# Middle attention of a four-layer network: scores held once in SBUF, queries in rows, weights turned by TensorE

## The chip, the cores and the metric

The kernel runs on the 8 cores of one Trainium2 chip. Every core holds one of the two batch elements and computes layers 0 to 2 and the second attention for it in full; only the last part of layer 3 is divided in quarters among the four cores of a batch element. The metric is the device time in microseconds of the slowest core.

## The reference, cut to what matters

The input is two images of 128 channels and 64 x 64 pixels. Four layers follow each other: a neighbourhood attention, a selective scan, a causal attention with a mixture of experts, and a second causal attention with a long convolution. The change concerns the causal attention of layer 2, over the 4096 pixels as tokens of width 128, with one head:

```python
def _L2_attn_ref(query, Wq, Wk, Wv):
    q = jnp.einsum('btd,du->btu', query, Wq)
    k = jnp.einsum('btd,du->btu', query, Wk)
    v = jnp.einsum('btd,du->btu', query, Wv)
    T = v.shape[1]
    scores = jnp.einsum('bqu,bku->bqk', q, k) / jnp.sqrt(jnp.asarray(T, jnp.float32))
    causal = jnp.tril(jnp.ones((T, T), dtype=jnp.float32))
    scores = scores + NEG * (1.0 - causal)
    attn = jax.nn.softmax(scores, axis=-1)
    context = jnp.einsum('bqk,bku->bqu', attn, v)
    return context
...
    t = _to_tokens(x)
    t = t + _L2_attn_ref(_ln_t(t), L2_attn_Wq, L2_attn_Wk, L2_attn_Wv)
    t = t + _L2_ffn_ref(_ln_t(t), L2_ffn_router_w, L2_ffn_router_b, L2_ffn_expert_w, L2_ffn_expert_b)
```

## The kernel before

The stages run one after the other; a stage is a set of programs, one for each engine, whose order is written out by hand and which wait for each other with semaphores. `X` holds the 4096 tokens in SBUF, channels in partitions. The middle attention is the stage `attention_l2` (L879). `project_qkv` (L1148) normalizes the tokens and makes queries, keys and values, each as a high part rounded to a shorter float type and a low part, the rest; a product of two such numbers is three matmuls (high by high, high by low, low by high). During it GpSimd fills three constant tiles.

`causal_attention` (L894) then works on 8 rows of 512 queries (`s`, 0 to 7). Row `s` sees 4(s+1) blocks of 128 keys (`j`), 144 such units in all, of which 32 lie on the diagonal and are narrower. The scores are made twice:

- For the maxima (`maximum`, L958 on TensorE, L1080 on VectorE): tiles with 128 queries in partitions and 512 keys in columns, three matmuls at L955, a causal one of 16 bits at L966 on the diagonal, and one reduction by VectorE at L1085. The maxima of row s+1 are spread over the units of row s (`maxima_at`). At the end of a row VectorE splits the maxima in three 16-bit parts (L1090 to L1095), TensorE turns them (L974), and VectorE puts them in three partitions of `minus_max` (L1099).
- For the weights (`score`, L977): tiles with 128 keys in partitions and 512 queries in columns: three matmuls at L955, one at L982 that subtracts the maximum by a matmul of ones with `minus_max`, and a causal one at L984 on the diagonal.

ScalarE takes the exponential of such a tile twice (L1035 in full, L1036 rounded to the high part). GpSimd subtracts one from the other for the low part (L1063). VectorE adds the full weights of a row up (L1107, L1110), for the denominators. Three units later (`L2_LAG`) TensorE weighs the values: `weigh`, L1002, L1003 and L1005, of which the first waits for the high part and the third for the low part. The column sums of the added weights are one matmul in full precision (`denominators`, L992); ScalarE copies them (L1041), VectorE inverts them (L1120) and multiplies the contexts by them (L1124), and GpSimd adds the product to `X` (L1055).

What other lines the text names: L299, L332 are the layer norm's mean on TensorE and subtraction on VectorE; L2128, L2184, L2064 are the exponential with a sum, the taking of scores with a minimum, and the transposes of layer 0; L2503 is a matmul of the selective scan; L1289, L1300 and L1303 are matmuls of the experts, where the program waits between L1300 and L1303.

Of the kernel before, what the change touches and what calls it, by code (L numbers as in the profile page):

```python
# [25 lines left out]
P = 128  # L26
# [397 lines left out]
MAX_LAG, MAX_RATE = 8, 1.25  # L424
HEADS_LAG, HEADS_AFTER_MAXIMA, SPREAD_RING = 7, 2, 2
# [450 lines left out]
L2_MAX, L2_EXP, L2_W, L2_LAG = 2, 2, 4, 3  # L876


def attention_l2(nc, k, dram, X):  # L879
    with ExitStack() as c:  # L880
        m = Memory(nc, c)
        w = k["l2_w"]
        XN = m.sb("l2_xn", [P, TOK])
# [3 lines left out]
        minus_max, ones = m.sb("l2_minus_max", [P, T], BF16), m.sb("l2_ones", [P, P], BF16)  # L887
        ones32 = m.sb("l2_ones32", [P, P])
        for b in range(BATCH):
            project_qkv(nc, k, f"l2p{b}", b, X, XN, w, q, kk, v, minus_max, ones, ones32)  # L890
            causal_attention(nc, k, f"l2s{b}", 1.0 / T ** 0.5, q, kk, v, minus_max, ones, ones32, X[:, b * T:(b + 1) * T])


def causal_attention(nc, k, tag, scale, q, kk, v, minus_max, ones, ones32, x):  # L894

    with ExitStack() as c:
        m = Memory(nc, c)
        max_ps, exp_ps = m.ps(f"{tag}_max_ps", [P, L2_MAX, CH]), m.ps(f"{tag}_exp_ps", [P, L2_EXP, CH])
        out_ps, acc_ps = m.ps(f"{tag}_out_ps", [P, 2, CH]), m.ps(f"{tag}_acc_ps", [P, CH])
        turn_ps = m.ps(f"{tag}_turn_ps", [P, 2 * CH], BF16)  # L900
        full = m.sb(f"{tag}_full", [P, L2_W, CH])
        high, low = m.sb(f"{tag}_high", [P, L2_W, CH], F32R), m.sb(f"{tag}_low", [P, L2_W, CH], F32R)
        acc, den = m.sb(f"{tag}_acc", [P, 2, CH]), m.sb(f"{tag}_den", [P, CH])
        recip, scaled = m.sb(f"{tag}_recip", [P, CH]), m.sb(f"{tag}_scaled", [P, CH])
        part_max = m.sb(f"{tag}_part_max", [P, SB, NSB])
        minus, rest = m.sb(f"{tag}_minus", [P, SB]), m.sb(f"{tag}_rest", [P, SB])
        parts = m.sb(f"{tag}_parts", [P, SB, 32], BF16)
        names = ("max_ready", "reduced", "step", "split", "turned", "placed", "exp_ready", "weighted", "high_made",
                 "low_made", "summed", "used", "acc_copied", "den_ready", "den_copied", "inverted", "scaled_made", "added")
        (max_ready, reduced, step, split, turned, placed, exp_ready, weighted, high_made, low_made, summed, used,  # L910
         acc_copied, den_ready, den_copied, inverted, scaled_made, added) = (m.sem(f"{tag}_{n}") for n in names)
        block = c.enter_context(nc.Block())

# [4 lines left out]
        def blocks_to(s):  # L918
            return SB * s * (s + 1) // 2
# [4 lines left out]
        def slot(s, j):  # L924

            return blocks_to(s) + j + max(0, s - 1) + (1 if s and j >= DEN_AT else 0)

        def den_slot(s):
            return slot(s + 1, DEN_AT) - 1 if s + 1 < NSB else blocks_to(NSB) + NSB - 1

        DEN_AT = 4

        def maxima_at(s, j):

            if s + 1 == NSB:
                return range(0)
            chunks, steps = SB * (s + 2), SB * (s + 1) - 2
            return range(chunks * j // steps, chunks * (j + 1) // steps) if j < steps else range(0)

        def exp_free(eng, place):  # L940

            before = place - L2_EXP
            if before < 0:
                return
            for s in range(NSB):
                if den_slot(s) == before:
                    eng.wait_ge(den_copied, s + 1)
                    return
            eng.wait_ge(high_made, before + 1 - sum(den_slot(s) < before for s in range(NSB)))

        @block.tensor
        def _(pe):
            def product(out, left, rows, right, cols):
                for n, (i, j) in enumerate(((0, 0), (0, 1), (1, 0))):
                    mm = pe.matmul(out, left[i][:, rows], right[j][:, cols], start=(n == 0), stop=(n == 2), skip_group_check=True)  # L955
                return mm

            def maximum(s, n):  # L958
                g = blocks_to(s) + n
                t, ck = n // (s + 1), n % (s + 1)  # L960
                width = (t + 1) * P if ck == s else CH
                bank = max_ps[:, g % L2_MAX, :]
                need(pe, reduced, g + 1 - L2_MAX)
                mm = product(bank[:, 0:width], q, slice((SB * s + t) * P, (SB * s + t + 1) * P), kk, slice(ck * CH, ck * CH + width))
                if ck == s:
                    mm = pe.matmul(bank[:, t * P:width], k["ident16"][:, :], k["causal16"][:, :], start=False, stop=True,  # L966
                                   skip_group_check=True)
                mm.then_inc(max_ready, 1)

            def turn(s):  # L970
                pe.wait_ge(split, s + 1)
                need(pe, placed, s)
                for t in range(SB):
                    mm = pe.transpose(turn_ps[96:128, t * P:(t + 1) * P], parts[:, t, :], k["ident16"][:, :])  # L974
                mm.then_inc(turned, 1)

            def score(s, j):  # L977
                place, q0 = slot(s, j), first_query(s, j)
                bank, cols = exp_ps[:, place % L2_EXP, :], slice(s * CH + q0, (s + 1) * CH)
                exp_free(pe, place)  # L980
                product(bank[:, q0:CH], kk, slice(j * P, (j + 1) * P), q, cols)
                mm = pe.matmul(bank[:, q0:CH], ones[:, :], minus_max[:, cols], start=False, stop=True, skip_group_check=True)  # L982
                if j >= SB * s:
                    mm = pe.matmul(bank[:, q0:q0 + P], k["ident16"][:, :], k["causalT16"][:, :], start=False, stop=True,  # L984
                                   skip_group_check=True)
                mm.then_inc(exp_ready, 1)

            def denominators(s):
                place = den_slot(s)
                exp_free(pe, place)  # L990
                pe.wait_ge(acc_copied, s + 1)
                pe.matmul(exp_ps[:, place % L2_EXP, :], ones32[:, :], acc[:, s % 2, :], start=True, stop=True)\  # L992
                  .then_inc(den_ready, 1)

            def weigh(s, j):
                g, q0 = blocks_to(s) + j, first_query(s, j)
                at = g % L2_W
# [10 lines left out]
            for n in range(SB):  # L1008
                maximum(0, n)
# [1794 lines left out]
```

## Time and profile before

| what | us |
|---|---|
| median of 3 runs | 2821.54 |
| the three runs | 2809.87, 2821.54, 2985.11 |
| the profiled execution | 2829.38 |
| its span, slowest core | 2827.6 |
| spans of the 8 cores | 2790.4 to 2827.6 |

A profile is one execution, taken on the slowest core. The span goes from its first to its last instruction, and all times in the views count from the span's start. PE is TensorE's matmuls, PEld its weight loads, DVE VectorE, ACT ScalarE, POOL GpSimd. The granted clock is a share of TensorE's 2.4 GHz; its lower level is 0.50. The durations of matmuls overlap, because their ends are modelled: the distance between two starts tells what one costs.

### The profile page before, as it was taken

The numbers are of one execution on the slowest core, as the hardware profiler recorded it, in microseconds if no ns is written. First come the engines' busy times: TensorE is split into PE (matmuls) and PEld (weight loads), VectorE is DVE, ScalarE is ACT, GpSimd is POOL, SyncE is SP. The second block draws the span as 40 slices with busy tenths as digits, with TensorE's granted clock in tenths as the row PEclk, the third lists the DMA queues.
The fourth block names the chain that finished last, engine by engine and source line by source line (L and its number), as shares of the span: only waits on it lengthen the run. The fifth ranks groups of instructions, "written<-read, shape, count | busy, mean of one in ns | idle before, by whom it ended". The sixth has DMA issues, their size and how long they took to land. (4 is left out here: it accounts for less than half of the span.)

```text
span 2827.6 us, 38988 instructions; the slowest of 8 cores (2790.4 to 2827.6 us)
## 1 busy us (share of the span) xinstructions
PE 2435.0 (86%) x13273; PEld 1304.0 (46%) x13273; DVE 2048.8 (72%) x3694; ACT 1467.6 (52%) x2611; POOL 983.7 (35%) x747
## 2 busy tenths in 40 slices
PE   4989957878888688999978789999999999976998
PEld 3767722333333246777756333333333333323675
DVE  5767765999999966666556568778888887645443
ACT  4867744555555442444520225646666676633653
POOL 2233223887788833455654420000000000021442
PEclk9999977898888998999989759989999999997889
DMA  3000001222222200000000330001001000125442
GB/s 106 2 2 2 2 24 53 79 79 83 92 81 84 79 3 1 1 1 1 1 9 1 71 116 32 4 5 53 6 12 48 5 3 5 31 90 177 136 140 63
DMA packets 61465, 126.17 MB, mean 45 GB/s; under 512 B 11004, under 2 KB 39012, under 8 KB 55588
## 3 DMA queue, kind: packets, MB, share of 16 engines
q1 hardware_dynamic: 60548, 112.99, 12.9%
q0 software_dynamic: 720, 10.68, 1.0%
q8 instruction: 108, 1.77, 0.3%
q14 instruction: 89, 0.73, 0.1%
HBM read 96.97 MB, written 23.27 MB: 43 GB/s over the span
## 5 line engine op out<-in xcount | busy, mean ns | idle before, releaser
L829 DVE TENSOR_REDUCE l3s_part_max<-l3s_max_ps 128x1 f32<-128x512 f32 (+3 forms) x1152 | 674.1, 640 | 190.6 <-PE l3s_max_ps L723 127.7
L813 ACT ACTIVATE l3s_weights<-l3s_exp_ps 128x1024 f32<-128x1024 f32 (+1 forms) x576 | 517.9, 953 | 377.7 <-PE l3s_exp_ps L695 234.5
L2503 PE MATMUL ss_y_ps<-ss_hc,ident 128*128 128x512 f32 x512 | 279.1, 673 | 64.6 <-DVE ss_hc L2684 32.8
L2624 POOL TENSOR_TENSOR ss_drive<-ss_dx,ss_b_row 128x1024 f32<-128x1024 f32 x128 | 316.4, 2490 | 15.9 <-DVE ss_h L2674 15.3
L2674 DVE TENSOR_TENSOR_SCAN ss_h<-ss_decay,ss_state,ss_drive 128x512 f32<-128x512 f32 x256 | 312.8, 1263 | 0.2
L746 PE MATMUL l3s_out_ps<-l3s_weights,l_v_all 128*32 128x512 f32 (+3 forms) x2304 | 304.6, 591 | 0.0
L601 POOL TENSOR_TENSOR l_part<-l_q,l_k 128x512 f32<-128x512 f32 x8 | 10.2, 1269 | 843.7 <-DMA l_k<-l_ctx 843.7
L2567 ACT ACTIVATE ss_decay<-ss_delta,mb_a 128x512 f32<-128x512 f32 x256 | 176.4, 691 | 238.0 <-DVE ss_h L2674 237.9
L723 PE MATMUL l3s_max_ps<-l_k,l_q 48*128 48x512 f32 (+3 forms) x576 | 199.9, 503 | 43.2 <-DMA l_k<-l_part 21.7
L1063 POOL TENSOR_TENSOR l2s_low<-l2s_full,l2s_high 128x512 fp32r<-128x512 f32 (+2 forms) x144 | 171.8, 1196 | 185.2 <-ACT l2s_high L1036 168.4
L723 PE MATMUL l3s_max_ps<-l_part 48*128 48x512 f32 (+3 forms) x576 | 184.0, 467 | 15.9 <-DVE l3s_part_max L829 10.9
L2503 PEld LDWEIGHTS ss_y_ps<-ss_hc,ident 128*128 128x128 f32 x512 | 102.7, 210 | 195.1 <-issue 87.9
L723 PEld LDWEIGHTS l3s_max_ps<-l_k,l_q 48*128 48x128 f32 x576 | 88.3, 201 | 206.0 <-DVE l3s_part_max L829 158.5
L1035 ACT ACTIVATE l2s_full<-l2s_exp_ps 128x512 f32<-128x512 f32 (+2 forms) x144 | 81.0, 562 | 194.9 <-PE l2s_exp_ps L982 144.0
L2128 ACT ACTIVATE na_prob<-na_neg,na_low 128x330 f32<-128x330 f32 x256 | 143.7, 562 | 62.7 <-DVE na_low L2184 62.7
L1866 DVE TENSOR_TENSOR lf_w_low<-lf_w_ps,lf_w_high 128x512 bf16<-128x512 f32 x128 | 87.1, 691 | 112.9 <-ACT lf_w_high L1854 112.3
L1085 DVE TENSOR_REDUCE l2s_part_max<-l2s_max_ps 128x1 f32<-128x512 f32 (+2 forms) x144 | 92.0, 645 | 101.9 <-PE l2s_max_ps L955 90.4
L723 PEld LDWEIGHTS l3s_max_ps<-l_part 48*128 48x128 f32 x576 | 79.3, 187 | 182.5 <-DVE l3s_part_max L829 157.3
L2184 DVE CUSTOM_DVE_ANT_0 na_neg<-na_s_ps,na_table 128x330 f32<-128x330 f32 x256 | 113.0, 498 | 68.1 <-PE na_s_ps L2056 67.8
L1783 PE MATMUL lf_w_ps<-lf_toep,lf_u 128*128 128x512 f32 x384 | 142.6, 491 | 14.7 <-DMA lf_u<-stu_u_freq 12.1
L1768 POOL TENSOR_TENSOR lf_toep<-stu_toep_raw,lf_toep 128x544 fp32r<-128x544 f32 x64 | 86.3, 1349 | 150.9 <-ACT lf_toep L1839 150.9
L955 PE MATMUL l2s_max_ps<-l_k,l_q 128*128 128x512 f32 (+3 forms) x432 | 130.0, 424 | 7.0 <-DVE l2s_part_max L1085 4.2
(382 smaller groups left out, 4796.0 us busy)
## 6 DMA issues: line engine op xcount, KB each, us to landing
ss_b_row<-ss_rows_dram SPq DMA_DIRECT2D x32, 1024.0 KB, 4.8
stu_toep_raw<-stu_spectra SPq DMA_DIRECT2D x128, 136.0 KB, 3.2
ss_c_row<-ss_rows_dram SPq DMA_DIRECT2D x40, 256.0 KB, 4.8
l_qk<-l_part POOLq DMA_DIRECT2D x4, 2048.0 KB
stu_u_freq<-ot_u_hat SPq DMA_DIRECT2D x32, 256.0 KB, 4.0
lf_u<-stu_u_freq SPq DMA_DIRECT2D x32, 256.0 KB, 3.3
l_ctx<-l3s_out SPq DMA_DIRECT2D x128, 34.0 KB
l_part<-l_qk SPq DMA_DIRECT2D x32, 128.0 KB
```

The lines of the kernel that those rows point to most:

```text
L723: mm = pe.matmul(max_ps[:, g % M_RING, 0:width], q[p % 2][r:r + QROWS, (SB * s + t) * P:(SB * s + t + 1) * P], kk[p % 2][u][r:r + QROWS, c ...
L746: mm = pe.matmul(out_ps[r:r + 32, q0:CH], v_all[:, at:at + 32], weights[:, e % PW_RING, u, q0:CH], start=(j < 2), stop=(j >= SB * s + SB - ...
L813: act.activation(weights[:, e % PW_RING, :, q0:CH], exp_ps[:, e % E_RING, :, q0:CH], ACT.Exp, scale=scale)\
L829: dve.tensor_reduce(part_max[:, u, t, ck:ck + 1], max_ps[:, g % M_RING, 0:width], AX, ALU.max).then_inc(reduced, 1)
L955: mm = pe.matmul(out, left[i][:, rows], right[j][:, cols], start=(n == 0), stop=(n == 2), skip_group_check=True)
L1063: pool.tensor_tensor(low[:, g % L2_W, q0:CH], full[:, g % L2_W, q0:CH], high[:, g % L2_W, q0:CH].bitcast(F32), ALU.subtract).then_inc(low_ ...
L1783: mm = pe.matmul(w_ps[:, g % W_BANKS, :], u[:, un, f, par, :], toep[tn][:, s % T_RING, :, late:late + OWN_R * NK], start=(un + tn == 0), s ...
L2128: act.activation(prob[:, g % PROB_RING, :], neg[:, h, :], ACT.Exp, scale=-1.0, bias=low[:, h:h + 1], accum_out=total[:, t % RING, h:h + 1] ...
L2503: mm = pe.matmul(y_ps[:, half, :], k["ident"][:, :], hc[:, g % HC_RING, half, :], start=(n == 0), stop=(n == NST - 1), skip_group_check=True)
L2567: act.activation(decay[:, s % A_RING, :], delta[:, g // NST % 2, half, :], ACT.Exp, scale=a[:, half, g % NST:g % NST + 1])\
L2624: pool.tensor_tensor(drive[:, g % U_RING, :, :], dx[:, c % 2, :, :], row, ALU.mult).then_inc(S["driven"], 1)
L2674: dve.tensor_tensor_scan(h[:, g % H_RING, half, :], decay[:, s % A_RING, :], drive[:, g % U_RING, half, :], state[:, g % NST, half:half + ...
```

## The change

Rows of queries and units stay. Each score tile (128 queries in partitions, up to 512 keys in columns) is made once. VectorE takes it out of PSUM with one operation that adds zero, scales, writes the tile to `prob` in SBUF and gives its maximum. `prob` has 36 places of 512 columns. When all tiles of a row are there, ScalarE exponentiates each in place, with minus the maximum as bias and the sum as a second result. TensorE turns 128 x 128 blocks of `prob` by four transposes for a unit; ScalarE copies the turned tile as the high part, and VectorE makes the low part. The weighing is the one of before. The denominators come from ScalarE's sums: VectorE adds them up, inverts them and multiplies them into an identity matrix, and a matmul of ones spreads the inverses over all partitions. PSUM is divided in 3 banks for scores and denominators, 3 for turned tiles and 2 for the contexts. GpSimd keeps only its additions to `X`.

In which step score tiles are made is listed ahead by `tiles_before`: a count of tiles for each unit, at a rate of up to 1.5 tiles in a unit, so that a row is there 5 units before its first exponential and no more than 36 places are taken. The fills of `ones` and `minus_max` in `project_qkv` go.

```diff
+L2_SCORES, L2_SLOTS, L2_TURNED, L2_LAG = 3, 36, 3, 3
+L2_AHEAD, L2_RATE = 5, 1.5
+
+def tiles_before():
+    tiles = score_tiles()
+    ends = [sum(tile[0] <= s for tile in tiles) for s in range(NSB)]
+    counts, after = [], 0
+    for u in range(NBLK - 1, -2, -1):
+        block = tiles[min(u + L2_AHEAD + 2, NBLK - 1)][0]
+        after = max(ends[block], after - L2_RATE)
+        counts.append(min(int(np.ceil(after)), L2_SLOTS + SB * ((u + 1) // SB)))
+    return counts[::-1]
...
+        def bank_free(eng, place):
+            if place >= L2_SCORES:
+                kind, n = places[place - L2_SCORES]
+                eng.wait_ge(reduced if kind == "tile" else den_copied, n + 1)
...
         @block.tensor
         def _(pe):
...
+            def scores(n):
+                s, ck, t = tiles[n]
+                wide = width(n)
+                bank_free(pe, places.index(("tile", n)))
...
+                for i, (a, b) in enumerate(((0, 0), (0, 1), (1, 0))):
+                    mm = pe.matmul(out, q[a][:, rows], kk[b][:, cols], start=(i == 0), stop=(i == 2), skip_group_check=True)
...
+            def turn(u):
+                s, j = units[u]
+                first = first_query(s, j) // P
+                need(pe, low_made, u + 1 - L2_TURNED)
+                for t in range(first, SB):
+                    n = units_to(s) + j // SB * SB + t
+                    pe.wait_ge(exped, n + 1)
+                    mm = pe.transpose(turned_ps[:, u % L2_TURNED, t * P:(t + 1) * P],
+                                      prob[:, n % L2_SLOTS, j % SB * P:(j % SB + 1) * P], k["ident"][:, :])
                 mm.then_inc(turned, 1)
...
+            def weigh(u):
...
+                pe.wait_ge(high_made, u + 1)
                 pe.matmul(out, v[0][:, j, :], high[:, at, q0:CH], start=(j == 0), stop=False, skip_group_check=True)
                 pe.matmul(out, v[1][:, j, :], high[:, at, q0:CH], start=False, stop=False, skip_group_check=True)
+                pe.wait_ge(low_made, u + 1)
...
+            def denominators(s):
+                bank_free(pe, places.index(("den", s)))
+                pe.wait_ge(spread_made, s + 1)
+                pe.matmul(score_ps[:, bank_of(("den", s)), :], ones32[:, :], row[:, :, :].rearrange("p t q -> p (t q)"), start=True, stop=True)\
+                  .then_inc(den_ready, 1)
+
+            pe.wait_ge(preset, 2)
+            for n in made_at(-1):
+                scores(n)
+            for u in range(NBLK + L2_LAG):
+                if u < NBLK:
+                    turn(u)
+                    if units[u][0] and units[u][1] == DEN_AT:
+                        denominators(units[u][0] - 1)
+                    for n in made_at(u):
+                        scores(n)
+                if u >= L2_LAG:
+                    weigh(u - L2_LAG)
             denominators(NSB - 1)
 
         @block.scalar
         def _(act):
+            def exponents(n):
+                s, ck, t = tiles[n]
+                at = prob[:, n % L2_SLOTS, 0:width(n)]
+                act.wait_ge(shifted, s + 1)
+                need(act, totaled, s - 1)
+                act.activation(at, at, ACT.Exp, bias=minus[:, s % 2, t:t + 1], accum_out=sums[:, s % 2, t, ck:ck + 1]).then_inc(exped, 1)
+
+            def copy_high(u):
+                q0 = first_query(*units[u])
+                act.wait_ge(turned, u + 1)
+                need(act, used, u + 1 - L2_TURNED)
+                act.activation(high[:, u % L2_TURNED, q0:CH], turned_ps[:, u % L2_TURNED, q0:CH], ACT.Copy).then_inc(high_made, 1)
...
+            for u in range(NBLK):
+                copy_high(u)
+                if units[u][0] and units[u][1] == DEN_AT:
+                    copy_den(units[u][0] - 1)
+                while done <= u + L2_AHEAD and done < NBLK:
+                    exponents(done)
+                    done += 1
...
         @block.vector
         def _(dve):
+            def take(n):
+                s, ck, t = tiles[n]
+                wide = width(n)
+                dve.wait_ge(scored, n + 1)
+                if n >= L2_SLOTS:
+                    dve.wait_ge(turned, SB * ((n - L2_SLOTS) // SB + 1))
+                dve.tensor_tensor_reduce(prob[:, n % L2_SLOTS, 0:wide], score_ps[:, bank_of(("tile", n)), 0:wide],
+                                         zero[:, :].to_broadcast([P, wide]), scale, NOTHING, ALU.add, ALU.max,
+                                         part_max[:, s % 2, t, ck:ck + 1]).then_inc(reduced, 1)
+                if ck == s and t == SB - 1:
...
+            def make_low(u):
+                q0, at = first_query(*units[u]), u % L2_TURNED
+                dve.wait_ge(high_made, u + 1)
+                dve.tensor_tensor(low[:, at, q0:CH], turned_ps[:, at, q0:CH], high[:, at, q0:CH].bitcast(F32), ALU.subtract)\
+                   .then_inc(low_made, 1)
+
+            def spread_inverses(s):
+                dve.wait_ge(exped, units_to(s + 1))
+                need(dve, added, s)
+                dve.tensor_reduce(total[:, :], sums[:, s % 2, :, 0:s + 1], AX, ALU.add).then_inc(totaled, 1)
+                dve.wait_ge(totaled, s + 1)
+                dve.reciprocal(total[:, :], total[:, :]).then_inc(inverted, 1)
+                dve.wait_ge(inverted, s + 1)
+                dve.tensor_tensor(row[:, :, :], k["ident"][:, :].unsqueeze(1).to_broadcast([P, SB, P]),
+                                  total[:, :].unsqueeze(2).to_broadcast([P, SB, P]), ALU.mult).then_inc(spread_made, 1)
...
+            for u in range(NBLK + 2):
+                if u < NBLK:
+                    for n in made_at(u):
+                        take(n)
+                if u >= 2:
+                    make_low(u - 2)
+                if u < NBLK and units[u][0]:
+                    s, j = units[u]
+                    if j == 0:
+                        spread_inverses(s - 1)
+                    if j == DEN_AT + 4:
                         emit(s - 1)
...
-        @block.gpsimd
-        def _(pool):
-            for a, value in ((ones, 1.0), (minus_max, 0.0), (ones32, 1.0)):
-                pool.memset(a[:, :], value)
```

## Rows read from the trace of the kernel before

**Rows 1.** The page, busy time and instructions of each engine over the span.
```profile
PE 2435.0 (86%) x13273; PEld 1304.0 (46%) x13273; DVE 2048.8 (72%) x3694; ACT 1467.6 (52%) x2611; POOL 983.7 (35%) x747
```

**Rows 2.** By tile: durations ns min/median/max, then first and last start.
```profile
L955 PEld LDWEIGHTS l2s_max_ps<-l_k,l_q x432: 186/189/354, 1058.6 to 1354.5; 128*128 128x128 f32 x144
...
L1124 DVE TENSOR_TENSOR l2s_scaled<-l2s_out_ps,l2s_recip x8: 690/691/692, 1102.9 to 1417.4; 128x512 f32<-128x512 f32 x8
```

**Rows 3.** Windows: length; PE, PEld, DVE, ACT, POOL busy; granted clock; DMA.
```profile
1058.50:1070.00 11.50, 8.81 (x32) 5.94 (x32) 4.17 (x13) 1.09 (x2) 0.80 (x1) 0.56 0.00 1
...
1200.00:1360.00 160.00, 156.35 (x723) 115.57 (x722) 104.89 (x172) 68.01 (x132) 83.50 (x69) 1.00 0.00 1
```

**Rows 4.** Groups of the stage: busy us, mean ns | idle before, releaser.
```profile
L1085 DVE TENSOR_REDUCE l2s_part_max<-l2s_max_ps 128x1 f32<-128x512 f32 (+2 forms) x144 | 92.0, 645 | 101.9 <-PE l2s_max_ps L955 90.4 <-PE l2s_max_ps L966 10.8
...
L1110 DVE TENSOR_TENSOR l2s_acc_ps<-l2s_acc_ps,l2s_full 128x512 f32<-128x512 f32 (+2 forms) x136 | 87.9, 646 | 24.3 <-ACT l2s_full L1035 22.6
...
L1035 ACT ACTIVATE l2s_full<-l2s_exp_ps 128x512 f32<-128x512 f32 (+2 forms) x144 | 81.0, 562 | 194.9 <-PE l2s_exp_ps L982 144.0 <-PE l2s_exp_ps L984 51.0
```

**Rows 5.** Timeline, PE and ACT, last row of queries: start us, duration us.
```profile
1396.41 0.39 PE L982 MATMUL l2s_exp_ps<-l_minus_max,l_ones 128*128 128x512 bf16 x1
...
1397.32 0.86 PE L955 MATMUL l2s_exp_ps<-l_q,l_k 128*128 128x512 f32 x3
1398.03 0.39 PE L982 MATMUL l2s_exp_ps<-l_minus_max,l_ones 128*128 128x512 bf16 x1
...
1396.84 0.60 ACT L1035 ACTIVATE l2s_full<-l2s_exp_ps 128x512 f32<-128x512 f32 x1 [0.53 <-PE l2s_exp_ps L982]
1397.33 0.59 ACT L1036 ACTIVATE l2s_high<-l2s_exp_ps 128x512 fp32r<-128x512 f32 x1
```

**Rows 6.** Timeline, layer 0: ScalarE, VectorE and TensorE.
```profile
300.67 0.56 ACT L2128 ACTIVATE na_prob<-na_neg,na_low 128x330 f32<-128x330 f32 x1
...
301.23 0.56 ACT L2128 ACTIVATE na_prob<-na_neg,na_low 128x330 f32<-128x330 f32 x1
...
300.04 0.50 DVE L2184 CUSTOM_DVE_ANT_0 na_neg<-na_s_ps,na_table 128x330 f32<-128x330 f32 x1
...
300.46 0.50 DVE L2184 CUSTOM_DVE_ANT_0 na_neg<-na_s_ps,na_table 128x330 f32<-128x330 f32 x1
...
302.05 0.87 PE L2064 MATMUL na_t_ps<-ident,na_prob 128*110 128x128 f32 x6
```

**Rows 7.** Timeline, experts, TensorE: two groups of matmuls with a wait between.
```profile
1470.53 0.48 PE L1300 MATMUL moe_flat_ps<-moe_gate_t,moe_eb 64*128 64x128 f32 x2
1470.94 0.71 PE L1303 MATMUL moe_flat_ps<-ident,moe_quarter 128*128 128x128 f32 x4
1471.41 1.64 PE L1289 MATMUL moe_expert_ps<-moe_ew_part,moe_x_part 128*128 128x512 f32 x6
```

**Rows 8.** Timeline: one handover from TensorE to VectorE, one back.
```profile
1243.80 0.40 PE L1002 MATMUL l2s_out_ps<-l2s_high,l_v 128*128 128x512 f32 x1
...
1244.00 0.69 DVE L1085 TENSOR_REDUCE l2s_part_max<-l2s_max_ps 128x1 f32<-128x512 f32 x1 [1.86 <-PE l2s_max_ps L955]
...
1020.71 0.69 DVE L332 TENSOR_TENSOR l_xn<-X,l2p_ln_mean 128x512 f32<-128x512 f32 x1 [7.25 <-PE l2p_ln_mean L299]
...
1021.45 0.28 PEld L299 LDWEIGHTS l2p_ln_mean<-X,mean_w 128*128 128x128 f32 x1 [0.65 <-DVE l_xn L332]
```

**Rows 9.** Timeline, TensorE in layer 1 and in the experts: idle time before.
```profile
975.50 1.98 PE L2503 MATMUL ss_y_ps<-ss_hc,ident 128*128 128x512 f32 x4 [1.26 <-DVE ss_hc L2684]
...
1464.14 2.93 PE L1289 MATMUL moe_expert_ps<-moe_ew_part,moe_x_part 128*128 128x512 f32 x6 [3.02 <-DVE moe_scaled L1407]
```

**Rows 10.** Windows around those, and of layer 0; columns as in rows 3.
```profile
300.00:340.00 40.00, 39.43 (x487) 30.75 (x487) 30.42 (x123) 32.93 (x106) 8.08 (x26) 1.00 0.01 2
970.00:1000.00 30.00, 21.11 (x47) 7.75 (x46) 30.00 (x27) 14.80 (x30) 29.95 (x13) 1.00 0.17 61
...
1462.00:1468.00 6.00, 3.86 (x9) 2.60 (x10) 3.27 (x6) 0.00 (x0) 2.66 (x2) 0.55 0.00 0
```

More of the change, by code:

```diff
@@ L894, in causal_attention @@
-def causal_attention(nc, k, tag, scale, q, kk, v, minus_max, ones, ones32, x):
+        with ExitStack() as c2:
+            XN = Memory(nc, c2).sb("l2_xn", [P, TOK])
+            project_qkv(nc, k, "l2p", 0, X, XN, k["l2_w"], q, kk, v)
+        causal_attention(nc, k, "l2s", 1.0 / T ** 0.5, q, kk, v, X)
+def causal_attention(nc, k, tag, scale, q, kk, v, x):
     with ExitStack() as c:
         m = Memory(nc, c)
[L898 to L911, printed above, removed]
@@ L912, in causal_attention @@
         block = c.enter_context(nc.Block())
+        tiles, before = score_tiles(), tiles_before()
+        units = [(s, j) for s in range(NSB) for j in range(SB * (s + 1))]
         def need(eng, sem, count):
@@ L940, in exp_free, with width, made_at @@
[L940 to L949, printed above, removed]
+        def width(n):
+            s, ck, t = tiles[n]
+            return (t + 1) * P if ck == s else CH
+        def made_at(u):
+            return range(before[u], before[u + 1]) if u >= 0 else range(before[0])
@@ new lines, in causal_attention @@
+        DEN_AT = 1
+        places = []
+        for u in range(-1, NBLK):
+            if u > 0 and units[u][0] and units[u][1] == DEN_AT:
+                places.append(("den", units[u][0] - 1))
+            places += [("tile", n) for n in made_at(u)]
+        places.append(("den", NSB - 1))
+        def bank_free(eng, place):
+            if place >= L2_SCORES:
+                kind, n = places[place - L2_SCORES]
+                eng.wait_ge(reduced if kind == "tile" else den_copied, n + 1)
@@ L951, in _, with bank_of @@
+        def bank_of(entry):
+            return places.index(entry) % L2_SCORES
         @block.tensor
         def _(pe):
[L953 to L964, printed above, removed]
-                if ck == s:
-                    mm = pe.matmul(bank[:, t * P:width], k["ident16"][:, :], k["causal16"][:, :], start=False, stop=True,
-                                   skip_group_check=True)
-                mm.then_inc(max_ready, 1)
@@ L970, in turn @@
[L970 to L974, printed above, removed]
-                mm.then_inc(turned, 1)
[L977 to L986, printed above, removed]
@@ L1051, in _ @@
         def _(pool):
[L1052 removed]
+            pool.memset(zero[:, :], 0.0).then_inc(preset, 1)
+            pool.memset(ones32[:, :], 1.0).then_inc(preset, 1)
+            for s in range(NSB):
                 pool.wait_ge(scaled_made, s + 1)
                 at = slice(s * CH, (s + 1) * CH)
[L1055 to L1066 removed]
```

178 lines of the change are left out of this document (39 added, 139 removed).

## The prediction

> **What bounds the kernel now.** I read the page first: TensorE is the busiest engine of the span, 86%, VectorE next with 72% [rows 1]. That is a mean over six layers, so I went to the stage that the change touches. The tiles of the middle attention give its bounds: its first weight load is at 1058.6, its last division of a context row starts at 1417.4 and lasts 0.69, so the attention takes 359.5 us of the span [rows 2]. Everything outside keeps its instructions, but for three fills by GpSimd in the projection ahead of it, for which nobody waits. The stretches of the stage come next [rows 3]: from 1200 to 1360 TensorE is busy 156.35 of 160 us at a granted clock of 1.00 (2.4 GHz) with 723 matmuls, one in 0.22 us. There it is the bound. The first 11.5 us ran at 0.56, near the lower level of 1.2 GHz. The groups of the stage show what the others do for each of the 144 units of 128 keys by 512 queries: VectorE one maximum and one addition, 0.65 us each, ScalarE two exponentials of 0.56 [rows 4]. In the last row of queries (a row is 512 of them), where no maxima are left, the chain is 7 matmuls in 1.62 us (1396.41 to 1398.03); three of them take 0.71 (1397.32 to 1398.03), so 0.23 each [rows 5]. A full unit with its maximum has 10 of them, 2.3 us.
>
> **The change on TensorE.** Scores are no longer made twice: 3 score matmuls and the one that subtracts the maximum go, and 4 transposes come. Their price: six transposes of the first layer take 0.87 with the end of the last one [rows 6]. Four matmuls of 128 columns in the experts take 0.71, while the next starts after 0.47, so such an end is 0.24, and a transpose is (0.87 - 0.24) / 6, 0.11 to 0.12 [rows 6, 7]. Four are 0.48. But here each transpose has a wait of its own. Bounds: no cost, since the 7 long matmuls of [rows 5] keep their 0.23 with two such waits among them; or that of L1300 to L1303, where a pair with a wait behind it takes 0.41 and a pair without 0.235, so 0.18 each [rows 7]. I take 0.03, nearer to the first since each transpose's data has long been there: a turn of 0.60, with bounds of 0.43 and 1.20. A full unit is then 6 x 0.23 + 0.60 = 1.97 us of TensorE in place of 2.3.
>
> **On VectorE and ScalarE.** The taking of a score tile (add zero, scale, write, maximum) is the form that the first layer runs on 330 columns: 0.50 us, the next one 0.42 after it, its accumulator read between [rows 6]. At 512 columns VectorE's operations last 0.69 [rows 8], so 0.61 from start to start; the upper bound is 0.69 + 0.09, without overlap. The low part, which GpSimd made, is 0.69 more. ScalarE: one exponential with a sum and a pointer as bias, 0.56 from start to start at 330 columns [rows 6], between 0.56 and 0.87 at 512; I take 0.70, and 0.49 for the copy (1396.84 to 1397.33) [rows 5]: 1.19. By totals TensorE would still be the bound, and it would gain.
>
> **The wait that the order makes.** The ring of turned tiles has three places. So turn(u) waits for low_made of unit u-3. VectorE makes that low part in its step u-1, behind the tiles that step u-1 takes, and those wait for scores that TensorE issues in its own step u-1, after turn(u-1). Behind the waiting transpose TensorE holds the next scores and the weighing of u-3; VectorE's next tile waits for those scores. That is a closed loop: turn, scores, take, low, turn. The weighing (three matmuls, 0.684 at 0.228 each, as long as the scores of a tile) lies inside it, beside the take. Handovers: VectorE started 0.20 after the matmul behind its last one had started (1243.80 to 1244.00), TensorE's load 0.05 after VectorE's end (1021.40 to 1021.45) [rows 8]. A step with k tiles costs 0.60 + 0.68k + 0.20 + 0.61 + 0.69 + 0.05 = 2.15 + 0.68k: 2.83 for one, 3.52 for two. (Tiles come 0.68 apart, more than the 0.61 of a take, so TensorE sets their pace.)
>
> How many tiles each step has is the planner's list, counted out by its own rule (rate 1.5, 5 ahead, 36 slots): 15 tiles before the first turn; then of 144 steps 60 with none (28 scattered, 32 in the last row), 44 with one, 37 with two, one with three, two with four. That is 84 steps with 129 tiles: 84 x 2.15 + 129 x 0.684 = 268.8 us. A step without a tile is TensorE's 0.60 + 0.68 = 1.28, with ScalarE's 1.19 close behind: 55 x 1.28 and five narrow ones at the end of 0.9: 75 us. In the last row that beats 1.62 by 0.3 a unit.
>
> The rest, each worked from the same prices. Narrow tiles on the diagonal give back about 12: 24 score tiles by 0.2 (a mean of 5/8 width, a causal matmul more), their takes by 0.1, 15 narrow turns and lows by 0.33. At each new row of queries the inverses (three VectorE operations, about 1.1) hold up the denominator's matmul by 0.6, and that matmul itself, which before did not stand in a loop, lasts 0.9: 7 times 1.5, with the small reduction some 11. The first 15 tiles: 12, since the first 4 us or so run at the lower clock, as in [rows 3]. The end (low, inverses, denominators, copy, product): 5. What I cost at nothing: the inverses and products of VectorE otherwise lie in the 1.5 us in which it waits for scores; without that gap they would cost 1.1 and 0.7 per row, 14 in all. No DMA is issued by either version.
>
> Sum: 268.8 + 75 - 12 + 11 + 12 + 5 = 359.8, against 359.5: what the engines save, the loop takes back. The profiled execution took 2829.4 (span 2827.6); the median of the runs is 2821.5, so I predict 2822.
>
> **The clock.** In the loop TensorE stands still some 0.9 us in each step. In the second layer it stood still for 1.26 ahead of such bursts, again and again, and in the experts once for 3.02 [rows 9]; the granted clock was 1.00 over 30 us of the first, and 0.55 over 1462 to 1468 around the second [rows 10]. I take the full clock. A quarter of the stage at half clock would add about 50 (a quarter of rival 3's price).
>
> The first layer turns its weights in the same way, and its stretch 300 to 340 ran at 1.00 [rows 10]. The Trainium skill (TensorE: Matmul & The Clock Gate, "Part 4: PE-mode transpose") says that for such transposes the full clock did not come on. By that rule the stage would take rival 3's time; the trace does not agree, with its 1.00, as far as a layer can tell in which other matmuls stand between the transposes.
>
> **Rivals.**
> 1. The ring's wait is covered, and TensorE's own work sets the stage: 6 sets of 67,584 columns at 0.23 per 512 are 182, 528 transposes 79 (at 0.15), causal and denominators 9, start and end 17: 287, so about 73 less, 2749. For it: TensorE has the most work and was full before. Against it: the order of VectorE's queue, read above; low(u-3) can't come before the take of step u-1.
> 2. Slower: the waits between the transposes keep the next weights from loading, at the place and price of L1300 to L1303. The turn is then 1.20: 84 x 0.6 + 55 x 0.6 = 83 more, 2905. It decides from about 0.25 per transpose, where 2% is reached. For it: the pair of [rows 7] shows it each time. Against: there the wait follows a load of 64 rows, another form.
> 3. Half clock throughout: a step is 1.0 + 1.37k + 0.20 + 1.30 + 0.05, one without tiles 2.4: 84 x 2.55 + 129 x 1.37 + 137 and some 25 for the rest make 553, so 193 more, 3015. For it: the stage's own start ran at 0.56 [rows 3]. Against it: the first layer, with transposes among its matmuls, ran at 1.00, and so did a stretch with gaps of 1.26 [rows 10].
> That the scores are still made twice can't be: the second set is gone from the code.
>
> **How the numbers follow.** The forecast has 0.73, rival 1 0.15, rival 2 0.08, rival 3 0.04. About 2% (56 us) is what a measurement of this kernel tells from no change. The unknown prices alone (a turn of 0.43 to 1.20, a take without overlap +14, an exponential of 0.87 up to +5, part of the stage at half clock) reach from -19 (84 x 0.17 and 55 x 0.09) to beyond the 2%. Leaving out rival 1's far half and the two slow rivals, the range is 2755 to 2870. Faster by over 2%: 0.15; within: 0.73; slower: 0.12.
>
> **What would show it.** Right: the attention again lasts 345 to 375 us; a step with one tile takes 2.7 to 2.9 and one with two 3.4 to 3.6, with TensorE waiting about 0.9 for VectorE's low part ahead of a turn; in the last row of queries 1.2 to 1.35 a unit; a clock near 1.00 behind the first few microseconds; TensorE's share of the stage falls. Wrong: TensorE without a gap ahead of its turns and a stage below 300 (rival 1); transposes 0.25 apart or more (rival 2); a clock of 0.5 in the stage (rival 3).

## The result, and the profile after

The changed kernel took 2791.4 us (median of 4 runs, 2785.5 to 2793.9) beside 2840.1 for the kernel before; the ratio of their runs is 0.9887, with a 95% interval of 0.9852 to 0.9922. It became faster by 1.1%, about 32 us, where no change was forecast. Runs in which the cores of a die ran clearly longer at a lower granted clock are left out of every ratio here, but not out of the medians; milder cases stay in both.

The page after, first its head and then the busy time of each engine over the span (to be read beside [rows 1]); the profiled execution itself took 2793.85 us:

```profile
span 2792.1 us, 38931 instructions; the slowest of 8 cores (2773.4 to 2792.1 us)
...
PE 2356.4 (84%) x13161; PEld 1248.3 (45%) x13161; DVE 2015.0 (72%) x3797; ACT 1494.1 (54%) x2755; POOL 809.7 (29%) x602
```

TensorE's 2356 us have come down by 79, VectorE's by 34, GpSimd's by 174. That is much more than the time has moved, so the stage is looked at by itself. Its first weight load and its last product, by tile (duration in ns: least, median, most; then first and last start), answer to [rows 2]:

```profile
L974 PEld LDWEIGHTS l2s_score_ps<-l_k,l_q x432: 186/188/353, 1057.0 to 1349.2; 128*128 128x128 f32 x144
```

```profile
L1100 DVE TENSOR_TENSOR l2s_row<-l2s_out_ps,l2s_row x8: 678/679/690, 1092.3 to 1398.5; 128x512 f32<-128x512 f32 x8
```

From 1057.0 to 1398.5 and 0.7 more: 342.2 us, where 359.5 were before and 359.8 were forecast. The same stage in windows (length, then busy time of PE, PEld, DVE, ACT and POOL, granted clock, DMA), beside [rows 3]:

```profile
1057.00:1070.00 13.00, 12.97 (x62) 10.20 (x63) 9.10 (x33) 3.22 (x10) 0.00 (x0) 0.87 0.00 1
1200.00:1360.00 160.00, 129.18 (x668) 95.33 (x669) 87.63 (x216) 80.76 (x200) 2.60 (x2) 1.00 0.00 1
1360.00:1392.00 32.00, 30.63 (x180) 24.31 (x179) 18.63 (x28) 30.94 (x79) 1.29 (x1) 1.00 0.01 2
```

The granted clock is 0.87 in the first 13 us (before, 0.56 over the first 11.5) and 1.00 behind them. In the middle TensorE is now busy 129 of 160 us (156 before): it waits. What it waits for, from 1070 to 1396 us (total us, times, longest):

```profile
PE l2s_turned_ps L987 <- DVE l2s_low L1083: 56.2, 81, 1.4
PE l2s_score_ps L1007 <- DVE l2s_row L1093: 2.7, 6, 0.5
```

So 81 times it stands ahead of a turn until VectorE has made a low part, 0.69 us each: the wait that the prediction had named, with some 0.9. One turn of the loop in the timeline, first a step with one tile (1083.67 to 1086.38), then one with two (to 1089.83):

```profile
1083.67 0.62 PE L987 MATMUL l2s_turned_ps<-ident,l2s_prob 128*128 128x128 f32 x4
...
1084.05 0.94 PE L974 MATMUL l2s_score_ps<-l_k,l_q 128*128 128x512 f32 x3
...
1084.83 0.39 PE L998 MATMUL l2s_out_ps<-l2s_high,l_v 128*128 128x512 f32 x1
...
1085.03 0.69 DVE L1072 CUSTOM_DVE_ANT_0 l2s_prob<-l2s_score_ps,l2s_zero 128x512 f32<-128x512 f32 x1 [1.60 <-PE l2s_score_ps L974]
...
1085.64 0.69 DVE L1083 TENSOR_TENSOR l2s_low<-l2s_turned_ps,l2s_high 128x512 fp32r<-128x512 f32 x1
...
1086.38 0.66 PE L987 MATMUL l2s_turned_ps<-ident,l2s_prob 128*128 128x128 f32 x4 [0.72 <-DVE l2s_low L1083]
...
1089.83 0.44 PE L987 MATMUL l2s_turned_ps<-ident,l2s_prob 128*128 128x128 f32 x2 [0.71 <-DVE l2s_low L1083]
```

The reader follows it along the starts: turn 1083.67, scores 1084.05, take 1085.03, low part 1085.64, its end and the next turn 1086.38. The step is 0.38 + 0.98 + 0.61 + 0.74 = 2.71 us. The weighing (1084.83) lies beside the take, and behind it TensorE is idle. Taken over the starts of all 144 turns of this core, the 44 steps with one tile have a median of 2.75 us, the 37 with two 3.44, the one with three 4.07, the two with four 4.6: some 2.07 us for any step with tiles, and 0.684 for each tile. The 59 steps without tiles between two turns have a median of 1.14.

TensorE's transposes and weight loads, by group (busy us, mean ns of one, then the idle time before them):

```profile
L987 PE MATMUL l2s_turned_ps<-ident,l2s_prob 128*128 128x128 f32 x528 | 88.6, 283 | 58.5 <-DVE l2s_low L1083 56.2 <-ACT l2s_prob L1031 1.7
...
L974 PEld LDWEIGHTS l2s_score_ps<-l_k,l_q 128*128 128x128 f32 x432 | 74.3, 193 | 15.3 <-POOL l2s_ones L1058 3.0 <-issue 2.9
...
L987 PEld LDWEIGHTS l2s_turned_ps<-ident,l2s_prob 128*128 128x128 f32 x528 | 60.2, 140 | 101.0 <-DVE l2s_low L1083 88.5 <-ACT l2s_prob L1031 5.1
```

A transpose is shown with 283 ns, but the four of a turn start 0.11 apart: the duration is not the distance to the next. Its weight load is 140 ns; that of a score is 193.

The last row of queries, where no scores are left (ScalarE between TensorE's lines), answers to [rows 5]:

```profile
1370.01 0.60 PE L987 MATMUL l2s_turned_ps<-ident,l2s_prob 128*128 128x128 f32 x4
...
1370.36 0.48 PE L998 MATMUL l2s_out_ps<-l2s_high,l_v 128*128 128x512 f32 x1
1370.38 0.59 ACT L1037 ACTIVATE l2s_high<-l2s_turned_ps 128x512 fp32r<-128x512 f32 x1
...
1370.85 0.72 ACT L1031 ACTIVATE l2s_prob<-l2s_prob,l2s_minus 128x512 f32<-128x512 f32 x1
...
1371.14 0.91 PE L987 MATMUL l2s_turned_ps<-ident,l2s_prob 128*128 128x128 f32 x4
...
1371.56 0.60 ACT L1037 ACTIVATE l2s_high<-l2s_turned_ps 128x512 fp32r<-128x512 f32 x1
1371.72 0.14 PEld L987 LDWEIGHTS l2s_turned_ps<-ident,l2s_prob 128*128 128x128 f32 x1 [0.33 <-ACT l2s_prob L1031]
```

ScalarE copies (1370.38), exponentiates (1370.85) and copies again (1371.56): 1.18 us a unit, and its turn at 1371.14 has to let its last weights wait 0.33 for an exponential of L1031. Three units of 1.14 and one of 1.44 make 1.21 on average. TensorE needs 1.14; ScalarE sets the pace here.

### The profile page after: what moved, and what is told of

Read it like the earlier page. It is cut to its first block and busy times, and to the rows that moved or that the text cites. A ratio compares the mean times of both kernels' runs of the same rounds, so it can differ in the third digit from the quotient of the medians.

```text
span 2792.1 us, 38931 instructions; the slowest of 8 cores (2773.4 to 2792.1 us)
## 1 busy us (share of the span) xinstructions
PE 2356.4 (84%) x13161; PEld 1248.3 (45%) x13161; DVE 2015.0 (72%) x3797; ACT 1494.1 (54%) x2755; POOL 809.7 (29%) x602
## 5 line engine op out<-in xcount | busy, mean ns | idle before, releaser
L1072 DVE CUSTOM_DVE_ANT_0 l2s_prob<-l2s_score_ps,l2s_zero 128x512 f32<-128x512 f32 (+2 forms) x144 | 92.9, 647 | 124.2 <-PE l2s_score_ps L974 96.7
L1037 ACT ACTIVATE l2s_high<-l2s_turned_ps 128x512 fp32r<-128x512 f32 (+2 forms) x144 | 80.7, 561 | 157.2 <-PE l2s_out_ps L1001 152.0
L1751 PE MATMUL lf_w_ps<-lf_toep,lf_u 128*128 128x512 f32 x384 | 131.5, 459 | 14.3 <-DMA lf_u<-stu_u_freq 10.4
L987 PE MATMUL l2s_turned_ps<-ident,l2s_prob 128*128 128x128 f32 x528 | 88.6, 283 | 58.5 <-DVE l2s_low L1083 56.2
L2576 POOL TENSOR_TENSOR ss_hc<-ss_h,ss_c_row 128x1024 f32<-128x1024 f32 x40 | 100.4, 2509 | 80.3 <-DVE ss_h L2642 80.3
```

Source lines behind the costliest of these rows:

```text
L1751: mm = pe.matmul(w_ps[:, g % W_BANKS, :], u[:, un, f, par, :], toep[tn][:, s % T_RING, :, late:late + OWN_R * NK], start=(un + tn == 0), s ...
L2576: pool.tensor_tensor(hc[:, g % HC_RING, :, :], h[:, g % H_RING, :, :], row, ALU.mult).then_inc(S["pool_weighed"], 1)
```

## The experiments

The attention stage of each run is given below from the start of its first score matmul to the start of its last product, on the same core. On this measure the kernel before has 358.7 to 358.8 us on four cores (the other four come up below), the changed kernel 341.2 to 341.5 on all eight. The eight cores of each experiment agree on it within 0.4 us, so that it is far sharper than the time of the program.

**The low part first.**

```diff
+                if u >= 2:
+                    make_low(u - 2)
                 if u < NBLK:
                     for n in made_at(u):
                         take(n)
-                if u >= 2:
-                    make_low(u - 2)
```

> VectorE makes the low part of unit u-2 ahead of the takes of step u instead of behind them; nothing else moves. Theory L (a closed loop sets the stage: a turn waits for the low part of three units before, and that stands behind the takes of the step before, so each step with tiles pays some 2.07 us beside 0.684 us for each tile): the low part no longer waits for scores, a step costs TensorE's own work, 0.41 + 0.68 k + 0.70 us, that is 1.8 us with one tile (measured now 2.75) and 2.5 us with two (3.44); 44, 37 and 3 steps and 59 without tiles of 1.14 make 247 us, with the start, the end and the row boundaries some 272 us for the stage (now 342.2), and about 2720 us for the program, if the clock stays granted in full. Theory C beside it (dense TensorE work on many cores brings the granted 0.81 level): two or more cores show 0.81 in the stage and take 300 to 320 us there, the program about 2750 to 2765 us. Rival W (TensorE's own work with its turns, or ScalarE's copies and exponentials, already fills the steps): stage and program unchanged, 342 and 2791 us.

The stage took 273.3 us, the program's ratio to the kernel before was 0.9682 (0.9635 to 0.9728), its profiled execution 2715.4. One operation on VectorE moved, and 68 us went. The waits of TensorE over the stage, and then two of its steps:

```profile
PE l2s_score_ps L1007 <- DVE l2s_row L1093: 6.1, 7, 0.9
...
PE l2s_turned_ps L987 <- DVE l2s_low L1083: 1.0, 3, 0.5
```

```profile
1166.19 0.60 PE L987 MATMUL l2s_turned_ps<-ident,l2s_prob 128*128 128x128 f32 x4
...
1168.01 0.39 PE L998 MATMUL l2s_out_ps<-l2s_high,l_v 128*128 128x512 f32 x1
...
1168.70 0.60 PE L987 MATMUL l2s_turned_ps<-ident,l2s_prob 128*128 128x128 f32 x4
...
1170.54 0.60 PE L987 MATMUL l2s_turned_ps<-ident,l2s_prob 128*128 128x128 f32 x4
```

The wait for low parts is 1.0 us in all, where it was 56.2. A step with two tiles is 2.51 (1166.19 to 1168.70), one with one 1.84 (to 1170.54). Over all turns the 84 steps with tiles sum to 187.4 us against 256.2; those without did not move (69.8 and 69.3). Theory L holds with its numbers, and the rival W is gone. Theory C did not come about in this execution, the one of this version whose stage can be seen: the clock did not fall in a stage that is now nearly full:

```profile
1070.00:1330.00 260.00, 250.12 (x1381) 200.74 (x1379) 182.32 (x439) 172.71 (x432) 9.08 (x7) 1.00 0.00 1
```

**A fourth turned tile**, which opens the same loop at another place:

```diff
-L2_SCORES, L2_SLOTS, L2_TURNED, L2_LAG = 3, 36, 3, 3
+L2_SCORES, L2_SLOTS, L2_TURNED, L2_LAG = 2, 36, 4, 3
...
-        high, low = m.sb(f"{tag}_high", [P, L2_TURNED, CH], F32R), m.sb(f"{tag}_low", [P, L2_TURNED, CH], F32R)
+        high, low = m.sb(f"{tag}_high", [P, 3, CH], F32R), m.sb(f"{tag}_low", [P, 3, CH], F32R)
```

> Four turned tiles in the ring instead of three, two score banks instead of three (the eight banks allow no more); the high and low parts keep their rings of three. Theory L: a turn waits for the low part of four units before, made a step earlier, so the loop closes over two steps and is covered: 1.8 us for a step with one tile, 2.5 to 2.8 with two (where the second bank comes round sooner), stage 265 to 285 us, program 2715 to 2735 us. Theory C: as in the run with the low part first, 300 to 320 us on the cores that show 0.81. Rival W: unchanged, 342 and 2791 us; a rival B (score banks are what is short): longer than 342 us.

282.4 us on all cores, ratio 0.9722 (0.9663 to 0.9782). Steps with one tile 1.85, with two 2.51; the step of a row's denominators and the next one 3.8 and 3.2, where with the low part first they were 3.5 and 2.5. The waits of TensorE over the stage:

```profile
PE l2s_score_ps L1007 <- DVE l2s_row L1093: 8.1, 7, 1.3
PE l2s_score_ps L974 <- ACT l2s_row L1041: 4.0, 5, 0.8
```

No turn waits for a low part any more. The second line is where two score banks are short: a score matmul waits until ScalarE has copied the denominators out of PSUM, a wait that is not among the matmuls' with the low part first and three banks. VectorE's order is the changed kernel's, so it is the ring's wait, not the order as such, that cost the time.

**The same tiles in fewer steps.**

```diff
-L2_AHEAD, L2_RATE = 5, 1.5
+L2_AHEAD, L2_RATE = 5, 3
...
+                if units[u][0] and units[u][1] == DEN_AT:
+                    copy_den(units[u][0] - 1)
                 copy_high(u)
-                if units[u][0] and units[u][1] == DEN_AT:
-                    copy_den(units[u][0] - 1)
```

> The planner may place three tiles in a step instead of one and a half: 46 steps with 132 tiles and 98 without, where there are 84 with 129 and 60 without (ScalarE copies the denominators ahead of the high part of the same step, which three tiles in a step require). The same work, only in fewer steps. Theory L (a fixed 2.07 us for each step with tiles, beside 0.684 us for each tile, and 1.14 us for a step without): 95.2 + 90.3 + 111.7 = 297 us against 173.9 + 88.2 + 68.4 = 330.5, so the stage goes from 342 to some 309 us, the program to some 2758 us. Rival W (TensorE's own work sets the steps): 342 us unchanged, or longer by the uneven steps. Theory C: 1.00 granted throughout or nearly, since gaps remain.

The stage took 312.3 us, 29 less than the changed kernel, of 33 expected: the loop stays closed, but fewer steps pay its fixed part. The program gained less, 2771 to 2779 us, with a ratio of 0.9856 (0.9796 to 0.9916). What is missing lies behind the stage: from its last product to the end of the span core 7, the slowest, needs 1407 us, core 2 needs 1379, and the slowest core of the changed kernel 1394. Two windows of core 2 in the attention of layer 3, and the same two of core 7:

```profile
1600.00:1650.00 50.00, 45.11 (x279) 19.81 (x277) 42.47 (x79) 26.18 (x32) 12.66 (x4) 0.95 0.13 38
1650.00:1700.00 50.00, 46.23 (x291) 18.68 (x288) 43.25 (x78) 28.94 (x34) 0.00 (x0) 0.97 0.12 37
```

```profile
1600.00:1650.00 50.00, 48.22 (x194) 19.11 (x192) 30.52 (x59) 18.58 (x22) 17.48 (x5) 0.50 0.18 54
1650.00:1700.00 50.00, 47.65 (x251) 18.73 (x250) 37.59 (x68) 24.15 (x29) 0.00 (x0) 0.77 0.08 26
```

Core 7 ran at first at the lower level (0.50) while core 2 had 0.95, and came through with 194 matmuls in place of 279. Why one core's clock rises later there was not tried.

**The kernel before, once more**, unchanged.

> The kernel before once more, unchanged. Theory C (part of the measured gain is the granted clock: in the profiled execution four cores ran part of this stage at 0.81 and took 375.6 us, four took 358.7 at 0.97 to 0.98, and two cores ran the long filter at 0.81 and took 209 to 214 us against 194): again some cores show 0.81 in the stage or in the filter, not of need the same ones, with 370 to 380 us and 205 to 215 us there, program 2810 to 2845 us. Rival O (the profiled execution was an odd one): all cores 358 to 360 us in the stage and 194 us in the filter, and the program at about 2800 us.

In this profiled execution rival O came out: 358.7 to 359.1 us on all eight cores, 193.5 to 198.1 in the filter (the long convolution of layer 3, from its first to its last operation on PSUM), 2807.4 us. In the profiled execution that the prediction started from, four cores had been slower. Core 0 there, over 50 us of the stage, then core 2 in the same 50 us:

```profile
core 0 of [0, 1, 2, 3, 4, 5, 6, 7], span 2815.7 us
1130.00:1180.00 50.00, 46.84 (x227) 34.89 (x229) 33.23 (x60) 19.37 (x40) 22.23 (x20) 1.00 0.00 1
```

```profile
core 2 of [0, 1, 2, 3, 4, 5, 6, 7], span 2818.4 us
1130.00:1180.00 50.00, 48.58 (x204) 36.47 (x203) 30.45 (x50) 17.57 (x35) 21.08 (x18) 0.81 0.00 0
```

Core 2 ran at 0.81 and did 204 matmuls where core 0 did 227. Cores 2 to 5 took 375.5 to 376.0 us for the stage; and cores 0 and 1 took 214.0 and 208.9 in the long filter, where the others needed 194 to 195. In the repeat core 4 has 0.98 over 160 us of the stage:

```profile
1100.00:1260.00 160.00, 150.42 (x685) 111.43 (x698) 107.72 (x178) 63.76 (x124) 77.98 (x66) 0.98 0.00 1
```

**One wait for each turn in place of four.**

```diff
+                pe.wait_ge(exped, units_to(s) + j // SB * SB + SB)
                 for t in range(first, SB):
                     n = units_to(s) + j // SB * SB + t
-                    pe.wait_ge(exped, n + 1)
```

> One wait for ScalarE's exponentials ahead of each turn, on the last of its four tiles, instead of one wait ahead of each of its transposes. Theory F (the waits inside a turn cost nothing, as the 0.41 us from the start of a turn to the first score matmul say): the stage stays at 340 to 343 us and the program within 5 us of the changed kernel. Rival V (the prediction's 0.03 us a wait is there, and the transposes are shorter than priced): three waits fewer in 144 turns, 144 x 3 x 0.03 = 13 us, stage 328 us. Rival H of the prediction in its weak form (waits hold back the weight loads of the next transpose): stage down by more than 13 us.

None of them (rival H is the prediction's rival 2): 346.5 us, 5 more than the changed kernel; ratio 0.9963 (0.992 to 1.0006). Steps with one tile (2.75) and two (3.44) did not move at all, so four waits in a row cost nothing there that one would save. Those without tiles rose from 69.3 to 75.0 us. In the last row two turns of TensorE, and what ScalarE and VectorE do between them, show why:

```profile
1385.87 0.60 PE L987 MATMUL l2s_turned_ps<-ident,l2s_prob 128*128 128x128 f32 x4
...
1386.71 0.73 ACT L1031 ACTIVATE l2s_prob<-l2s_prob,l2s_minus 128x512 f32<-128x512 f32 x1
...
1386.86 0.69 DVE L1083 TENSOR_TENSOR l2s_low<-l2s_turned_ps,l2s_high 128x512 fp32r<-128x512 f32 x1 [0.50 <-ACT l2s_high L1037]
1387.32 0.20 ACT L1031 ACTIVATION_READ_ACCUMULATOR l2s_prob<-l2s_prob,l2s_minus 128x1 f32 x1
...
1387.67 0.63 PE L987 MATMUL l2s_turned_ps<-ident,l2s_prob 128*128 128x128 f32 x4 [0.51 <-DVE l2s_low L1083]
```

The second turn is the first of a new group of four tiles. ScalarE's newest exponential (1386.71) has its sum read out until 1387.52, and the turn starts behind it; three transposes that could have started wait with the fourth. The profile names a low part as the releaser, since that ended last (1387.55), but it is that of the unit just turned, and this turn needs one of two units earlier: a releaser is inferred, and here the order of the code corrects it. Such a turn comes 1.80 after the one before, in place of 1.44 in the changed kernel. One wait ahead of each transpose is worth 5 us to the change.

**Each transpose issued twice.**

```diff
-                    mm = pe.transpose(turned_ps[:, u % L2_TURNED, t * P:(t + 1) * P],
+                    for _ in range(2):
+                        mm = pe.transpose(turned_ps[:, u % L2_TURNED, t * P:(t + 1) * P],
```

> Each transpose of the middle attention is issued twice into the same place; 528 transposes more, nothing else. It prices a transpose where it stands. Theory L (turns lie in the loop in steps with tiles, and on TensorE's full queue in the others, so all of them are on the path) with 0.10 us each: 528 x 0.10 = 53 us, stage 394 us, program 2844 us. With the prediction's 0.12 plus a wait of 0.03 each: 79 us, stage 420 us. Rival S (turns stand beside VectorE's work and have slack): stage below 360 us.

391.0 to 391.2 us, 49.6 more than the changed kernel: 49.6 / 528 = 0.094 us for a transpose on average. In steps with one tile it is 0.11 (3.19 against 2.75, for four), in the last row less, as ScalarE's pace had left room there. Nearly all of them are on the path, below the prediction's 0.15; only the steps in which the denominators are made did not move (3.88 with and without). Two turns of its last row, then the stage by group and in a window:

```profile
1400.16 1.03 PE L988 MATMUL l2s_turned_ps<-ident,l2s_prob 128*128 128x128 f32 x8
...
1401.72 1.03 PE L988 MATMUL l2s_turned_ps<-ident,l2s_prob 128*128 128x128 f32 x8
```

```profile
L988 PE MATMUL l2s_turned_ps<-ident,l2s_prob 128*128 128x128 f32 x1056 | 143.3, 277 | 56.6 <-DVE l2s_low L1084 56.5
```

```profile
1070.00:1440.00 370.00, 313.29 (x1870) 248.55 (x1869) 177.90 (x429) 173.91 (x423) 9.02 (x7) 1.00 0.00 1
```

A unit of that row is 1.56 us, where it was 1.21. With 1056 of them among 1870 matmuls the clock stayed at 1.00.

**The changed kernel, once more**, unchanged.

> The changed kernel once more beside the kernel before, in more rounds. If the change's own worth is what the stage shows between two undisturbed executions (358.8 against 341.4 us on all cores, 17.4 us) and the rest of the first comparison was granted clock in the runs of before: before at 2805 to 2812 us, the changed kernel at 2786 to 2795, ratio 0.993 to 0.995. If the 32 us are the change's own: ratio 0.988 to 0.990.

The ratio was 0.9921 (0.9887 to 0.9956), medians 2794.3 and 2817.4; the stage 341.4 to 341.5 on all cores. The 17.4 us of the stage are 17.4 / 2811 = 0.6%, a ratio of 0.9938, which lies inside this interval and just outside that of the first comparison. The ratio itself lies between the two that were expected, 0.988 to 0.990 and 0.993 to 0.995, and decides nothing. What decides is the mean granted clock of each core over a run, which is on record for the changed kernel's runs of both comparisons and for the kernel before from its repeats on. Twelve executions of the kernel before have no core below 0.924, and their mean is 2809.0 us; eight of the changed kernel have none, and theirs is 2791.4. These 17.6 us agree with the 17.4 of the stage, so that is what the change itself is worth. In this profiled execution it was the changed kernel that met the lower clock: its cores 0 and 1 took 211.2 and 213.1 us in the filter, the others 192 to 195. Core 0, then core 2, over the same 100 us of the filter:

```profile
2640.00:2740.00 100.00, 100.00 (x378) 69.96 (x384) 43.48 (x64) 56.33 (x98) 42.63 (x33) 0.83 0.50 130
```

```profile
2640.00:2740.00 100.00, 100.00 (x434) 69.04 (x432) 48.01 (x72) 62.00 (x111) 48.16 (x36) 1.00 0.58 143
```

**The low part first, and the denominators one unit later.** `DEN_AT = 2` in place of 1, on top of the first experiment.

> The low part first on VectorE, and a row's denominators made one unit later (third unit of the next row instead of its second). With the low part first TensorE waited 6.1 us in 7 places for the spread inverses ahead of the denominators. Theory L now has TensorE's own work as the bound: these 6.1 us go, stage 267 to 268 us after 273.3, program 5 to 6 us under the run with the low part first. Rival R (the wait only moves to another instruction, VectorE being late by then with spreads and takes): stage 273 us as before.

269.4 us, 3.9 less of the 6.1 expected: the first step of the pair falls from 3.5 to 1.65, but the next two come to 3.0 and 2.9 in place of 2.5 and 1.85, so a part of the wait moved (rival R, for a third): TensorE's score matmuls now wait 3.9 us in 5 places for ScalarE's copy of the denominators (L1041), which they did not with the low part first alone. Profiled execution 2707.5, ratio 0.9635 (0.9592 to 0.9678): the fastest version here, 3.6% faster than the kernel before and some 2.9% faster than the change as it was made (0.9635 / 0.9921).

## Why the prediction was wrong

The loop was read rightly. What failed is a term of its sum, the turn at 0.60 us: it took 0.41, so the loop did not take back what the engines save, and the stage became 17 us shorter where none were forecast. The starting point of 2822 was partly a matter of clock.

- **The loop** (turn, scores, take, low, turn) is there as read: TensorE waits 81 times for the low part, and two different edits that open it take 59 and 68 us from the stage. Rival 1, TensorE's own work, is what the stage becomes then: 273 us, where it had been put at 287. It had been right to give the loop the better chance; but the stage, at 342.2 us, lies under the 345 to 375 that were to show it.
- **The turn, priced at 0.60, is the term that failed.** From the first transpose to the first score it is 0.41 in the median. The 0.03 for a wait was nothing: of the two rows between which that price was put, the cheaper one held. And the price of a transpose, (0.87 - 0.24) / 6 in [rows 6], is 0.105, not the 0.12 that was used; four of them are 0.42, the turn as measured. On the other side, from the first score to the take it is 0.98, not 0.684 + 0.20: the 0.20 held, but the second of the three score matmuls starts 0.315 after the first, not 0.23. This miss hides half of the other, by luck: together a step's fixed part is 2.07, not 2.15.
- **By terms**, forecast and measured: steps with tiles, with their narrow ones and the row boundaries, 268.8 - 12 + 11 = 267.8 against 256.2; steps without 75 against 69.3 and a last one that lies in the end; start 12 against 11.4; end 5 against 5.3. Of the 11.6 us in the steps with tiles, 84 x 0.08 = 6.7 are the fixed part. Beside 2.07 + 0.684 for each tile, the second steps of rows 1 to 6, in which the denominators are made, are longer by 1.13 to 1.40, 7.1 in all, where 11 were put for the row boundaries (the last one lies in steps without tiles); the other steps are 13.0 shorter, where 12 were put for narrow tiles.
- **The last row** was put at 1.28 a unit by TensorE, with ScalarE's 1.19 close behind. TensorE needs 1.14, ScalarE is the bound, and the unit is 1.21.
- **Rivals 2 and 3** are excluded: with one wait for a turn the steps with tiles stayed as they were, and behind the first microseconds the clock was at 1.00 in every profile of the changed stage, with twice the transposes as well. By the rule on transposes that the prediction cited (the Trainium skill, TensorE: Matmul & The Clock Gate, "Part 4: PE-mode transpose") it would have been lower; this stage does not agree, with 1.00 over 370 us, in which other matmuls stand between the transposes.
- **"Everything outside keeps its instructions"** was true, and yet not all of the 32 us is the stage. 17.4 us are, and executions without a lower clock on any core differ by as much, 17.6. The profiled execution of before had two cores at 0.81 in the filter, which cost its slowest core some 15 us (208.9 against 194), and the median of 2822 was too high a base as well: without a lower clock that kernel comes to 2809. Against that base the kernel as forecast would have stood at 2809, and the changed one stood at 2791. That the rest of the first comparison is clock is argued, since the clocks of its runs of the kernel before are not on record, but for the profiled one.

## What to carry to other kernels

Look for loops, not only for busy engines: where a ring of n tiles is freed by an operation that stands in another engine's queue behind work which itself waits for the first engine, each step pays the whole way round, whatever the totals say. Such a loop is opened by an operation moved ahead in a queue or by one more tile: here one moved operation was worth four times the gain of the whole rewrite. And price a small operation from start to start, or issue it twice: the profile's 283 ns for a transpose was some three times what it cost here, and a wait for data that is long there cost nothing.

## What the hardware showed that was not expected

A granted clock of 0.81, between the two levels of 1.2 and 2.4 GHz, came in stretches of some 160 us, in either kernel, on some cores and not in every execution: cores 2 to 5 in this stage of before (1108 to 1271 us), cores 2 and 3 also before it (592 to 752), cores 0 and 1 in the filter of before and of the changed kernel. It came to cores in pairs: cores 0 and 1, 2 and 3, 4 and 5 entered it, and left it, within 0.3 us of each other, counted on each core's own span. The stage with the low part first, in which TensorE was busy 250 of 260 us on core 0 and as much on the others, showed 1.00 on all cores. The Trainium skill (TensorE: Matmul & The Clock Gate, "Part 1: The HAM clock gate") tells of a peak-current limit that takes a whole die to 13/16 of the clock under dense matmuls. The level agrees; that it holds for a die does not in these profiles, since cores 0 and 1 had 1.00 while cores 2 and 3 had 0.81. What sets it off was not settled.
